# A mask product for the low-rank term's two parts, its products in pairs of 64 rows, and a last tile that ends in two banks

## The diff under test

h's chunks are summed from chunk 7 on, two at a time, so that h is whole before the products of chunk 15. ScalarE rounds it, VectorE makes copy 1 the low part, and one matmul with a 0/1 mask (rows 0 to 63: column r takes the row with the same index within the rank) writes h's sum of parts back into the h bank; ScalarE and VectorE then split it again. b_parts now has the high part of B in the half-blocks of even 16 rows and the low part in those of odd 16 rows. The low-rank product of a tile uses 64 of the 128 rows, the lower half for even tiles and the upper half for odd ones, and stands in two blocks of eight matmuls. The last tile's three last chunks are computed for 256 columns at a time, the second 256 in bank 0. GpSimd waits for a stage's earlier store before it stores from it.

```diff
+H_FROM = 7            # was 8
+MASK_AFTER = 3
+TAIL = 3
 gpsimd:
+            pool.iota(column[:], [[0, P // RANK], [1, RANK]], base=0, channel_multiplier=0).then_inc(column_done, 1)
...
+                if n >= STAGE:
+                    pool.wait_ge(stored[n % STAGE], DMA * (n // STAGE))
 scalar, before piece 20:
                     act.wait_ge(h_summed, 1)
+                    nc.scalar.copy(g_parts[:], banks[H_BANK][:]).then_inc(g_hi_done, 1)
+                    act.wait_ge(h_whole, 1)
                     nc.scalar.copy(g_parts[:], banks[H_BANK][:]).then_inc(g_hi_done, 1)
 vector, before piece 20:
                     dve.wait_ge(g_hi_done, 1)
+                    g_low(H_ROWS)
+                    dve.wait_ge(g_hi_done, 2)
                     for first in (H_ROWS, 3 * H_ROWS):
-                        low = slice(first, first + H_ROWS)
-                        nc.vector.tensor_tensor(g_parts[low, :], banks[H_BANK][low, :], g_parts[low, :],
-                                                ALU.subtract).then_inc(g_lo_done, 1)
+                        g_low(first)
 vector, after chunk 6 (mask) and chunk 12 (b_parts):
+                    nc.vector.memset(mask[:].bitcast(F32), 0.0).then_inc(mask_step, 1)
...
+                    nc.vector.tensor_tensor(mask[0:P // 2, :], column[0:P // 2, :],
+                                            row_within[0:P // 2, 1:2].to_broadcast([P // 2, P]),
+                                            ALU.is_equal).then_inc(mask_step, 1)
...
-                    nc.vector.tensor_tensor(b_parts[P // 2:P, :], raw_b[P // 2:P, :], b_parts[P // 2:P, :],
-                                            ALU.subtract).then_inc(b_lo_done, 1)
+                    nc.vector.tensor_scalar(raw_b[:], raw_b[:], low_row[:], None, ALU.mult).then_inc(b_low_taken, 1)
+                    dve.wait_ge(b_low_taken, 1)
+                    nc.vector.scalar_tensor_tensor(b_parts[:], b_parts[:], high_sign[:], raw_b[:], ALU.mult,
+                                                   ALU.add).then_inc(b_lo_done, 1)
 vector, last tile:
+            dve.wait_ge(first_half_summed, 1)
+            dve.wait_ge(stored[n % STAGE], DMA * (n // STAGE))
+            take(n, 0, S // 2)
+            nc.vector.scalar_tensor_tensor(second, banks[n % BANKS][:, S // 2:S], bias_sb[:, n:n + 1],
+                                           x_raw[:, n, S // 2:S], ALU.add, ALU.add).then_inc(rest_taken, 1)
+            dve.wait_ge(rest_taken, 1)
             dve.wait_ge(w_used, PIECES)
-            dve.wait_ge(stored[(TILES - 1) % STAGE], DMA * ((TILES - 1) // STAGE))
-            take(TILES - 1, 0, S // 2)
-            take(TILES - 1, S // 2, S)
+            nc.vector.tensor_tensor(second, banks[TAIL_BANK][:, S // 2:S], second, ALU.add).then_inc(taken, 1)
 tensor:
             def add_lora(n, start, stop):
-                return pe.matmul(banks[n % BANKS][:], b_parts[:, n * P:(n + 1) * P], g_parts[:], start=start, stop=stop)
+                half = slice(n % 2 * P // 2, (n % 2 + 1) * P // 2)
+                return pe.matmul(banks[n % BANKS][:], b_parts[half, n * P:(n + 1) * P], g_parts[half, :],
+                                 start=start, stop=stop)
...
             for n in range(EARLY):
+                if n == MASK_AFTER:
+                    pe.wait_ge(mask_step, 2)
+                    pe.wait_ge(g_lo_done, 1)
+                    pe.matmul(banks[H_BANK][:], mask[:], g_parts[:], start=True, stop=True).then_inc(h_whole, 1)
...
             for n in range(EARLY):
                 add_lora(n, False, True).then_inc(early_summed, 1)
+            add_lora(EARLY, True, False)
...
+                    if (n, half) == (BANKS, 0):
+                        pe.wait_ge(taken, TILES - BANKS)
+                        for late in range(BANKS, TILES):
+                            add_lora(late, late > BANKS, False)
...
+            for side, bank in ((0, n % BANKS), (1, TAIL_BANK)):
+                if side == 1:
+                    pe.wait_ge(taken, TAIL_BANK + BANKS + 1)
+                first, end = side * S // 2, (side + 1) * S // 2
+                for c in range(CHUNKS - TAIL, CHUNKS):
+                    col = c - HALF
+                    for k in (HI_HI, LO_X, LO_W):
+                        ws = w_lo if k == LO_W else w_hi
+                        xs = x_lo if k == LO_X else x_hi
+                        last = pe.matmul(banks[bank][:, first:end], ws[:, i % RING, col * P:(col + 1) * P],
+                                         xs[:, c, first:end], start=(side == 1 and c == CHUNKS - TAIL and k == HI_HI),
+                                         stop=(c == CHUNKS - 1 and k == LO_W))
```

More of the change, by code:

```diff
@@ L29 @@
 H_BANK = BANKS - 1
+TAIL_BANK = 0
 HALF = CHUNKS // 2
@@ L38 @@
 STAGE = 4
+TAIL = 3
 COPIES, H_ROWS = 4, 2 * RANK
-H_FROM = 8
+MASK_AFTER = 3
+H_FROM = 7
 ADAPTER_AFTER, A_AFTER, B_LOAD, B_AFTER = 2, 7, 9, 12
@@ L60 @@
 TAKE_BEFORE = CHUNKS - 1 + RING
+assert 2 * (CHUNKS - 1 - H_FROM) == CHUNKS and EARLY % 2 == 1
 assert COPIES * H_ROWS == P and PIECE >= EARLY_W and 2 * HALF == CHUNKS
@@ L100, in build_program @@
         b_parts = sb("b_parts", [P, O], F32R)
+        column = sb("column", [P, P], I32)
+        mask = sb("mask", [P, P], F32R)
+        low_bit = sb("low_bit", [P, 1], I32)
+        low_row = sb("low_row", [P, 1])
+        high_sign = sb("high_sign", [P, 1])
         g_parts = sb("g_parts", [P, S], F32R)
@@ L132, in build_program @@
         h_summed = sem("h_summed")
+        h_whole = sem("h_whole")
+        column_done = sem("column_done")
+        mask_step = sem("mask_step")
+        b_row_done = sem("b_row_done")
+        b_low_taken = sem("b_low_taken")
         g_hi_done = sem("g_hi_done")
@@ L136, in build_program @@
         taken = sem("taken")
+        first_half_summed = sem("first_half_summed")
+        rest_taken = sem("rest_taken")
         def width(i):
@@ L236, in take, with g_low @@
                     taken, 1)
+            def g_low(first):
+                low = slice(first, first + H_ROWS)
+                nc.vector.tensor_tensor(g_parts[low, :], banks[H_BANK][low, :], g_parts[low, :],
+                                        ALU.subtract).then_inc(g_lo_done, 1)
             dve.wait_ge(lane_done, 1)
@@ L275, in _ @@
                 nc.vector.tensor_tensor(lo_of(i), raw_of(i), hi_of(i), ALU.subtract).then_inc(lo_done, 1)
+                if i == A_AFTER - 1:
+                    nc.vector.tensor_scalar(low_bit[:], lane[:, 0:1], RANK, None, ALU.bitwise_and).then_inc(b_row_done, 1)
+                    nc.vector.memset(mask[:].bitcast(F32), 0.0).then_inc(mask_step, 1)
+                    dve.wait_ge(column_done, 1)
+                    dve.wait_ge(within_done, 2)
+                    dve.wait_ge(mask_step, 1)
+                    nc.vector.tensor_tensor(mask[0:P // 2, :], column[0:P // 2, :],
+                                            row_within[0:P // 2, 1:2].to_broadcast([P // 2, P]),
+                                            ALU.is_equal).then_inc(mask_step, 1)
+                    dve.wait_ge(b_row_done, 1)
+                    nc.vector.tensor_scalar(low_row[:], low_bit[:], 1.0 / RANK, None, ALU.mult).then_inc(b_row_done, 1)
+                    nc.vector.tensor_scalar(high_sign[:], low_bit[:], -2.0 / RANK, 1.0, ALU.mult, ALU.add).then_inc(
+                        b_row_done, 1)
                 if i == A_AFTER:
@@ L280, in _ @@
                     dve.wait_ge(b_hi_done, 1)
-                    nc.vector.tensor_tensor(b_parts[P // 2:P, :], raw_b[P // 2:P, :], b_parts[P // 2:P, :],
-                                            ALU.subtract).then_inc(b_lo_done, 1)
+                    dve.wait_ge(b_row_done, 3)
+                    nc.vector.tensor_scalar(raw_b[:], raw_b[:], low_row[:], None, ALU.mult).then_inc(b_low_taken, 1)
+                    dve.wait_ge(b_low_taken, 1)
+                    nc.vector.scalar_tensor_tensor(b_parts[:], b_parts[:], high_sign[:], raw_b[:], ALU.mult,
+                                                   ALU.add).then_inc(b_lo_done, 1)
             for n in range(EARLY + (PIECES - TAKE_BEFORE) // 2, TILES - 1):
@@ L287, in _ @@
                 take(n, 0, S)
+            n = TILES - 1
+            second = stage[:, n % STAGE, S // 2:S]
+            dve.wait_ge(first_half_summed, 1)
[4 more added lines that the diff above has]
+            dve.wait_ge(rest_taken, 1)
             dve.wait_ge(w_used, PIECES)
-            dve.wait_ge(stored[(TILES - 1) % STAGE], DMA * ((TILES - 1) // STAGE))
-            take(TILES - 1, 0, S // 2)
-            take(TILES - 1, S // 2, S)
+            nc.vector.tensor_tensor(second, banks[TAIL_BANK][:, S // 2:S], second, ALU.add).then_inc(taken, 1)
         @block.tensor
@@ L335, in _ @@
             last.then_inc(w_used, 1)
-            h_next = 0
             for c in range(1, CHUNKS - 1):
@@ L351, in _ @@
                 if c >= H_FROM:
-                    for h in range(h_next, min(h_next + 2, c + 1)):
-                        h_chunk(h)
```

(41 more changed lines are left out.)

## The program it belongs to

```python
def reference(x, ids, base_weight, base_bias, lora_A_w, lora_B_w):
    result = jnp.einsum('bsd,od->bso', x, base_weight) + base_bias
    A = lora_A_w[ids]                              # (8, 16, 2048)
    Bw = lora_B_w[ids]                             # (8, 2048, 16)
    h = jnp.einsum('bsd,brd->bsr', x, A)
    return x + result + jnp.einsum('bsr,bor->bso', h, Bw)
```

## Where the time went without the edit

| | |
|---|---|
| three runs, us | 218.47, 196.85, 218.83 (median 218.47) |
| profiled execution, us | 196.85 |
| its span, slowest core (all: 193.9 to 194.9) | 194.9 |
| granted TensorE clock, by core | 0.998 to 1.000 |
| PE busy | 190.7 us, 98%, 840 matmuls |
| PE weight loads busy | 156.8 us, 80% |
| VectorE busy | 65.2 us, 33% |
| ScalarE busy | 46.6 us, 24% |
| chain that ended last | PE 98% |

### Its profile

How to read it: one execution, slowest core, us unless ns; L and a number is a source line. 1 busy time by engine, 2 the same in 40 slices (tenths; PEclk the granted TensorE clock), 3 DMA queues, 4 the chain that set the end, 5 groups by cost and what they waited for, 6 DMA issues and landing times.

```text
span 194.9 us, 2238 instructions; the slowest of 8 cores (193.9 to 194.9 us)
## 1 busy us (share of the span) xinstructions
PE 190.7 (98%) x840; PEld 156.8 (80%) x840; DVE 65.2 (33%) x75; ACT 46.6 (24%) x54; POOL 14.0 (7%) x27
## 2 busy tenths in 40 slices
PE   7999999999999999999999999999999999999993
PEld 5788888888888888888888888888888888888882
DVE  0657544950592012226716050230606041100101
ACT  2365616810922210232022222210122220000000
POOL 0000510300000000001511010000101010010100
PEclk9999999999999999999999999999999999999999
DMA  5997999999145233113771607153101001010101
GB/s 127 260 306 248 351 309 315 316 304 330 79 141 182 108 108 104 41 73 108 267 215 59 217 27 184 58 161 112 54 0 54 3 0 54 0 54 0 55 2 54
DMA packets 9210, 26.50 MB, mean 136 GB/s; under 512 B 1280, under 2 KB 1680, under 8 KB 9072
## 3 DMA queue, kind: packets, MB, share of 16 engines
q1 hardware_dynamic: 7344, 20.91, 34.4%
q0 software_dynamic: 1424, 5.12, 7.5%
q10 hardware_dynamic: 432, 0.33, 0.5%
HBM read 22.16 MB, written 4.19 MB: 135 GB/s over the span
## 4 chain that ended last, share of the span: by engine, by line
PE 98%; DVE 0%; DVEq 0%; issue 0%
PE bank L300 90%; PE bank L316 3%; PE bank L312 2%; PE bank L309 2%; PE bank L308 2%; DVE stage L234 0%; DVEq L84 0%; DVEq L289 0%; DVEq L288 0%
## 5 line engine op out<-in xcount | busy, mean ns | idle before, releaser
L300 PE MATMUL bank<-x_hi,w_hi 128*128 128x512 f32 x256 | 85.6, 391 | 0.0
L300 PE MATMUL bank<-x_lo,w_hi 128*128 128x512 f32 x256 | 85.2, 389 | 0.0
L300 PE MATMUL bank<-x_hi,w_lo 128*128 128x512 f32 x256 | 85.1, 389 | 0.0
L300 PEld LDWEIGHTS bank<-x_hi,w_hi 128*128 128x128 f32 x256 | 48.3, 189 | 10.2 <-issue 0.2
L300 PEld LDWEIGHTS bank<-x_lo,w_hi 128*128 128x128 f32 x256 | 48.0, 188 | 10.0
L300 PEld LDWEIGHTS bank<-x_hi,w_lo 128*128 128x128 f32 x256 | 48.0, 188 | 10.0
L218 ACT CAST w_hi<-w_raw 128x1024 fp32r<-128x1024 f32 (+1 forms) x33 | 33.0, 1000 | 86.9 <-PE bank L300 81.1
L275 DVE TENSOR_TENSOR w_lo<-w_raw,w_hi 128x1024 fp32r<-128x1024 f32 (+1 forms) x33 | 37.8, 1161 | 24.4 <-ACT w_hi L218 24.4
L234 DVE SCALAR_TENSOR_TENSOR stage<-bank,bias_sb,x_raw 128x512 f32<-128x512 f32 (+1 forms) x17 | 11.9, 718 | 77.3 <-PE bank L300 74.3
L194 POOL DMA_DIRECT2D out_t<-stage x15 | 8.2, 545 | 137.1 <-DVE stage L234 136.1
L255 DVE TENSOR_TENSOR x_lo<-x_raw,x_hi 128x512 fp32r<-128x512 f32 x15 | 10.3, 686 | 1.2 <-ACT x_hi L211 1.1
(11 more groups left out here) (25 smaller groups left out, 15.5 us busy)
## 6 DMA issues: line engine op xcount, KB each, us to landing
w_raw<-w_late SPq DMA_DIRECT2D x18, 512.0 KB, 4.7
w_raw<-w_early SPq DMA_DIRECT2D x15, 448.0 KB, 11.7
x_raw<-x_t SPq DMA_DIRECT2D x16, 256.0 KB, 12.3
out_t<-stage POOLq DMA_DIRECT2D x15, 256.0 KB, 2.8
w_raw<-w_early SPq DMA_DIRECT2D x1, 256.0 KB
w_raw<-w_early ACTq DMA_DIRECT2D x1, 192.0 KB, 4.3
out_t<-stage SPq DMA_DIRECT2D x1, 128.0 KB, 1.8
out_t<-stage ACTq DMA_DIRECT2D x1, 128.0 KB, 1.7
```

The source lines that it names most:

```text
L300: return pe.matmul(banks[n % BANKS][:], ws[:, i % RING, col * P:(col + 1) * P], xs[:, c, :], start=start, stop=stop)
```

## A guess before measuring

TensorE, busy 190.7 of 194.9 us, was taken to bound the kernel. Pairs -1.81, mask +0.23, tail -0.44 and weight loads +0.15 gave -1.9 us: from 196.85 to 195.0 us, range 193.9 to 197.2 us.

## On the chip

The edit saved 0.74% of the run time.

The changed kernel takes 216.77 us in the median of six runs (195.46 to 217.22), the kernel before 218.57 us (196.85 to 218.87). In four of the six runs of the changed kernel two cores of one die were granted a clock of about 0.86 and took some 215 us, so the runs compared are those near 196 us, 195.57 and 195.46 us after against 196.85 and 197.15 us before. Their ratio is 0.9926, with a 95% interval of 0.9902 to 0.995. That is 1.5 us off 196.85, between 1.0 and 1.9 us.

The account below looks back on a forecast made before the run.

Parts of the forecast that it names:

- The level: Whole kernel: 195.0 us after the change, counted from the profiled execution's 196.85 us; range 193.9 to 197.2 us.
- The direction: Whole kernel: faster, by 1%; chances: faster by over 2% 0.04, within 2% 0.93, slower by over 2% 0.03.
- the size: Whole kernel: 1.9 us less by estimate, summed as -1.81 + 0.23 - 0.44 + 0.15.
- Two low-rank products share one slot, which takes away 1.81 us: Low-rank products on TensorE: sixteen cost 3.62 us; pairs on different row halves run together, leaving eight slots, 1.81 us less.
- The mask product costs 0.23 us: TensorE, after h's last matmul: the added mask matmul adds 0.23 us.
- The casts and subtractions that it needs fit under the products of the last chunk of inputs, with 0.4 us to spare: Mask's chain under chunk 15: ready at 89.9, low-rank block starts at 90.3; no stall, 0.4 us to spare.
- The last tile, ended in two halves, brings 0.44 and costs 0.15 us, 0.29 in all: Kernel's end: one VectorE half less behind the last matmul, 0.44 us; less-hidden weight loads of eighteen half-width matmuls, 0.1 to 0.3.
- The rival, that the pairs run one after the other and a half-width matmul keeps the 0.226 us of a full one: Low-rank pairs and last tile: no sharing, weight loads set the pace; +0.23 - 0.44 + 2.03, 198.7 us; no separate chance.
- VectorE's extra work and GpSimd's waits lie beside the path: VectorE's work on B and mask lies in its idle time; the stores were waited for before; no cost counted.

## Afterwards

### Why the prediction was right in its direction and wrong in its numbers

**The level: wrong.** The forecast for the changed kernel was 195.0 us, range 193.9 to 197.2; the median of its times is 216.77 us, outside the range. The step that failed is the base from which the forecast counts down. It took the time of the profiled execution, 196.85 us, the lowest of three known times, said so, and let the range allow for neither of the other two, 218.47 and 218.83 us. The runs put the median before at 218.57 us and after at 216.77, 1.8 us less. The forecast's own 1.9 us taken off 218.47 would have given 216.6 us. Against its own base it was near: the two lowest times after are 195.46 and 195.57 us.

**The direction: right; the size: too large.** Forecast were 1.9 us less. The ratio of 0.9926 (0.9902 to 0.995) makes 1.5 us (1.0 to 1.9). The traces of the slowest cores, from the last product of h to the issue of the last store, show 1.06 us (107.83 before, 106.77 after), and the median span of a core at a granted clock of 0.99 or more fell from 194.6 to 193.6 us. In the profiled executions 0.4 us of the difference lie outside the slowest core's span (the time is 1.95 us above it before and 1.55 after), where the change does nothing; no run here explains them. That 1.5 is nearer to the forecast than 1.06 is luck.

**Two low-rank products share one slot, which takes away 1.81 us: mechanism right, term mis-sized.** The prediction counted eight slots of 0.226 us saved and nothing for the change between products of 128 rows and products of 64 rows. That change of height, put at nothing, is the step of this term that failed. Of the 1.81 us the trace shows 0.97. Pairs do run side by side: inside a block they start 0.23 us apart, and with all sixteen products on the same 64 rows each needs its own slot and the kernel's span rises by 1.8 us. But each block costs 0.42 us beside its slots: four steps, two on entry and two on exit, last 0.32 to 0.34 us instead of 0.227. Two blocks cost 0.84 us. This is the main cause of the measured outcome: more than two fifths of what the pairs save is given back at the edges of the blocks. Three runs bear it out. With the products at full height and every wait kept, the long steps disappear and the span rises by 0.9 to 1.0 us. With the products of all tiles on one half, they stay (0.44 us). With the second block cut into four lone pairs, three of them where TensorE waits for nothing, each added pair has 0.41 us, and the span rises by 1.1 to 1.4 us.

In the trace the first weight load of the other height starts 0.32 us behind the last matmul and not together with it, and the second one 0.1 us late, which makes the two long steps of an edge. The Trainium skill, "TensorEngine Tiling (Array Packing)", section "Key Properties", says that changing the tiling mode, not just the tile, drains TensorE. The traces agree that a change of height costs time (0.42 us for a block) and a change of half doesn't (steps of 0.23 us either way). Whether it is a drain that holds the load back, no run here shows.

**The mask product costs 0.23 us: right**, 0.23 for itself (87.48 to 87.71) and about 0.05 in longer steps behind it. **The casts and subtractions that it needs fit under the products of the last chunk of inputs, with 0.4 us to spare: right.** The last subtraction ended at 90.07 and TensorE was free at 90.46. The 0.32 us step at that place is not a wait for it: the same step stands before the second block, 17 us later, and before lone pairs that wait for nothing.

**The last tile, ended in two halves, brings 0.44 and costs 0.15 us, 0.29 in all: right to 0.1 us.** Half-width matmuls stand 0.12 us apart, so eighteen cost 0.12 us more than nine full ones, and 0.48 us less lies between the end of the stream and the last store's issue; 0.37 us in all by the trace. With the old tail put back alone, the stretch from the first low-rank product to that issue was 0.37 us longer. The rival, that the pairs run one after the other and a half-width matmul keeps the 0.226 us of a full one, is refuted on both counts.

**VectorE's extra work and GpSimd's waits lie beside the path: right.** VectorE is busy 68.1 us instead of 65.2, and behind the first 12 us, in which the first weights arrive, the trace has no wait of TensorE on any core.

### What to carry to other kernels

Products that fill half of the rows pay in pairs only if they are collected. Here one change to half height and back costs 0.42 us and each pair saves 0.227 us, so a lone pair loses 0.18 us and a block of four pairs saves 0.49 us, both measured; two pairs would about break even, by estimate from the same numbers. Gather as many as the free PSUM banks allow in one block, and look at the steps before and behind a block, not at the block alone.

Count a forecast of a median down from the median before, and state the difference apart from the level.

### What the runs showed that I had not expected

- A change of the height of the products lengthens two steps on entry and two on exit by about 0.1 us each (0.32, 0.34, then 0.33, 0.33 against 0.227 us), whether the block holds eight products in pairs or eight on one half; for a single pair the extras add up to the same 0.41 us.
- A 128x128 weight load for a 256-column fp32r matmul hardly holds it up: the starts lie 0.12 us apart, where half of a full slot would be 0.113, though one load is recorded with 0.19 us.
- Eight low-rank products at full height took 1.81 us before the change and 1.88 us behind the mask and with the new layout of B. This is open.
